# The adapter's up-projection: high and low halves side by side in the stationary tile

**Profiler page.** The page is one execution under the profiler, slowest core; times in us unless marked ns, Lnnn a source line. Parts: engine busy times, 40 slices in busy tenths (PEclk is TensorE's granted clock), DMA queues, the critical chain, the costliest instruction groups (busy, mean ns, idle before and its releaser), DMA issues.

```text
span 835.7 us, 14010 instructions
## 1 busy us (share of the span) xinstructions
PE 794.8 (95%) x4082; PEld 666.6 (80%) x4083; DVE 529.7 (63%) x916; ACT 269.9 (32%) x485; POOL 297.4 (36%) x254
## 2 busy tenths in 40 slices
PE   3899999999999999999999999999999999999964
PEld 2678888888888888888888888888888888888854
DVE  5974575756657575666757566575755667575566
ACT  4444333232232323323233333223332323332221
POOL 3325233442423334243333514333351433332152
PEclk9999999999999999999999999999999999999996
DMA  7351122040312303031130303113030310403130
GB/s 208 125 176 53 38 76 76 27 126 1 112 38 66 84 25 116 9 108 43 43 108 25 105 21 99 51 39 112 25 100 25 98 53 32 121 12 93 48 115 25
DMA packets 46870, 59.74 MB, mean 71 GB/s; under 512 B 7278, under 2 KB 32252, under 8 KB 46844
## 3 DMA queue, kind: packets, MB, share of 16 engines
q1 hardware_dynamic: 46844, 59.41, 24.2%
HBM read 51.00 MB, written 8.39 MB: 71 GB/s over the span
## 4 chain that ended last, share of the span: by engine, by line
PE 83%; DVE 10%; ACT 3%; issue 1%; DMA 1%; POOL 1%; SPq 0%; DVEq 0%; ACTq 0%; POOLq 0%
PE bank L406 22%; PE bank L401 21%; PE bank L402 21%; PE bank L545 7%; DVE x1p L1074 4%; PE bank L569 4%; DVE x L1070 2%; PE bank L555 2%; ACT x1p L724 2%; PE bank L577 2%; PE bank L496 1%; PE bank L522 1%; DMA x<-in_weights 1%; PE bank L526 1%; PE bank L523 1%
## 5 line engine op out<-in xcount | busy, mean ns | idle before, releaser
L956 DVE SCALAR_TENSOR_TENSOR hp<-bank,hp 128x512 fp32r<-128x512 f32 x128 | 88.0, 688 | 67.1 <-ACT hp L742 66.6
L742 ACT ACTIVATE hp<-bank 128x512 fp32r<-128x512 f32 x128 | 76.1, 595 | 156.0 <-PE bank L406 155.7
L1268 POOL TENSOR_TENSOR y<-x,adds 128x512 f32<-128x512 f32 x31 | 39.8, 1285 | 216.4 <-DVE x L1002 216.4
L401 PE MATMUL bank<-x1p,w_wi 128*128 128x512 f32 x256 | 100.8, 394 | 0.0
L406 PE MATMUL bank<-x1p,w_wi 128*128 128x512 f32 x256 | 100.7, 393 | 0.0
L402 PE MATMUL bank<-x1p,w_wi 128*128 128x512 f32 x256 | 100.7, 393 | 0.0
L406 PE MATMUL bank<-hp,w_wo 128*128 128x512 f32 x256 | 100.6, 393 | 0.0
L402 PE MATMUL bank<-hp,w_wo 128*128 128x512 f32 x256 | 100.2, 392 | 0.0
L401 PE MATMUL bank<-hp,w_wo 128*128 128x512 f32 x256 | 100.1, 391 | 0.0
L1284 POOL TENSOR_TENSOR y<-y,gains 128x512 f32<-128x512 f32 x31 | 40.1, 1295 | 121.3 <-DVE y L1055 118.9
L1244 POOL TENSOR_TENSOR x1p<-x_in,x1p 128x1024 fp32r<-128x1024 f32 x15 | 36.1, 2404 | 99.1 <-ACT x1p L724 99.1
(11 more groups left out here) (170 smaller groups left out, 1691.9 us busy)
## 6 DMA issues: line engine op xcount, KB each, us to landing
adds<-in_prof_adds SPq DMA_DIRECT2D x124, 128.0 KB, 2.9
x_in<-in_xT SPq DMA_DIRECT2D x16, 512.0 KB, 4.2
out_rows<-y SPq DMA_DIRECT2D x32, 256.0 KB, 2.4
sub_bias<-in_sub_b SPq DMA_DIRECT2D x124, 64.0 KB, 2.5
gains<-in_prof_g SPq DMA_DIRECT2D x124, 64.0 KB, 2.5
y<-in_weights SPq DMA_DIRECT2D x5, 512.0 KB, 3.5
x<-in_weights SPq DMA_DIRECT2D x5, 512.0 KB, 3.4
adds<-in_weights SPq DMA_DIRECT2D x5, 512.0 KB, 3.4
```

Of the source, the lines that this page charges most:

```text
L401: nc.tensor.matmul(bank, w(0), x(0), start=first, stop=False)
L742: nc.scalar.activation(hp[:, m % 2, 0, :], h_bank[m % 2][:, :], ACT.Relu).then_inc(h_hi, 1)
L956: V.scalar_tensor_tensor(out=hp[:, m % 2, 1, :], in0=h_bank[m % 2][:, :], scalar=0.0, in1=f32(hp[:, m % 2, 0, :]), op0=ALU.max, op1=ALU.su ...
L1268: G.tensor_tensor(y[:, half, :].rearrange("p (t c) -> p t c", c=D), x3v, bases_of[own][:, :, 0:D], ALU.add).then_inc(y_base, 1)
```

**Timings so far.**

| what | value |
|---|---|
| measured time | 837.16 us, median of 3 runs (836.69 to 838.5) |
| span of the profiled execution | 835.7 us |
| TensorE (PE) busy | 794.8 us, 95% |
| VectorE (DVE) busy | 529.7 us, 63% |
| ScalarE (ACT) busy | 269.9 us, 32% |
| GpSimd (POOL) busy | 297.4 us, 36% |
| chain that ended last | PE 83%, DVE 10%, ACT 3% |
| granted TensorE clock | 9 tenths or more in all slices but the last |
| one GpSimd add of 128x512 f32 (L1268), mean | 1285 ns |
| two ScalarE copies of 64x512 out of PSUM (L724), each, mean | 592 ns |

**Task.**

```python
x = x + low_rank(x, lang)              # L0
x = x + mlp_with_experts(x, expert)    # L1, hidden size 1024
x = x + x @ W_sub[expert].T + b_sub    # L2
# L3, with x as "hidden" and one profile per row of 64 tokens
z = relu(hidden @ down_w[profile] + down_b[profile])      # 64 x 128
y = hidden + z @ up_w[profile] + up_b[profile]            # 64 x 256
y = (y - mean(y)) * rsqrt(var(y) + 1e-5) * ln_g[profile] + ln_b[profile]
x = x + y
```

**Change tried.** In `y_of` a row's stationary tile holds the high part in columns 0 to 63 and the low part in columns 64 to 127. It is passed over the high and the low weights, eight passes for a half. Each row then leaves two partial sums in different halves of the partitions. Even and odd rows go to different banks. VectorE adds the partial sums that lie on their own partitions, in two operations of 64x512; ScalarE copies the others across to `y_other`; GpSimd adds `y_other` to `y`. `x3_of` of the second half moves behind `hidden(5)`, and on VectorE `stat` of the first half moves behind `x3_` of the second. The cut diff leaves out declarations, the destination of `zt`, and most of the last block's own code.

```diff
-        zpad = sb("zpad", [P, 2, HR * P], F32R)
+        z2p = sb("z2p", [P, HR * 2 * SEQ], F32R)
+        y_other = sb("y_other", [P, PAIRS * D])
...
-        y_bank, last_y_bank = [banks[5], banks[6]], [banks[5], banks[6]]
+        y_bank, last_y_bank = [(banks[5], banks[7]), (banks[6], banks[7])], [(banks[5], banks[6]), (banks[0], banks[1])]
...
# TensorE: y_of
-                pe.wait_ge(zt_hi, 2 * blk + half + 1)
-                for t in range(PAIRS):
-                    for r in (2 * t, 2 * t + 1):
-                        mm_hi_rows(*operands(r), r % 2 == 0)
-                    if t == 0:
-                        pe.wait_ge(zt_lo, 2 * blk + half + 1)
-                    for r in (2 * t, 2 * t + 1):
-                        last = mm_lo_rows(*operands(r), r % 2 == 1)
+                pe.wait_ge(zt_hi, 2 * blk + half + 1)
+                pe.wait_ge(zt_lo, 2 * blk + half + 1)
+                for r in range(HR):
+                    both = z2p_own[own][:, r, :, :].rearrange("p s c -> p (s c)")
+                    bank = bank_of[half][r % 2][:, (r // 2) * D:(r // 2 + 1) * D]
+                    for part in range(2):
+                        last = nc.tensor.matmul(bank, both, w_up[:, part, bass.ds(ps[r] * D, D)], start=part == 0, stop=part == 1)
                 last.then_inc(y_psum, 1)
+            def y_taken(done):
+                pe.wait_ge(y_own, done)
+                pe.wait_ge(y_moved, done)
# TensorE: step
                     pe.wait_ge(t1_masked, n + 1)
+                    y_taken(2 * blk_t)
                     x3_of(blk_t, 0, experts_of(blk_t, 0))
...
-                    pe.wait_ge(y_rows, 2 * blk_t)
                     x3t(blk_t, 0)
...
                     y_of(blk_t, 0, ps)
+                hidden(n, par, 5)
+                if tail:
+                    y_taken(2 * blk_t + 1)
                     x3_of(blk_t, 1, es)
-                hidden(n, par, 5)
                 outputs(n, 4)
                 if tail:
-                    pe.wait_ge(y_rows, 2 * blk_t + 1)
                     x3t(blk_t, 1)
...
                 hidden(n, par, 7)
                 if tail:
+                    if front:
+                        pe.wait_ge(x1_full, 2 * blk_f + 2)
                     y_of(blk_t, 1, ps)
# ScalarE
+            def y_move(blk, half, own=0, bank_of=y_bank):
+                if not own:
+                    act.wait_ge(y_rows, 2 * blk + half)
+                act.wait_ge(y_psum, 2 * blk + half + 1)
+                even, odd = bank_of[half]
+                copy(y_other_own[own][0:SEQ], even[SEQ:P, :])
+                copy(y_other_own[own][SEQ:P], odd[0:SEQ, :]).then_inc(y_moved, 1)
# ScalarE: step
                     zt(blk_t, 0)
-                    x3_lo(blk_t, 1)
+                    y_move(blk_t, 0)
                 h(n, 5)
...
                 if tail:
+                    x3_lo(blk_t, 1)
                     x3t(blk_t, 1)
...
                 h(n, 7)
+                if tail:
+                    y_move(blk_t, 1)
# VectorE: y_
-                V.tensor_tensor(y[:, half, :], bank_of[half][:, :], y[:, half, :], ALU.add).then_inc(y_rows, 1)
+                even, odd = bank_of[half]
+                V.tensor_tensor(y[0:SEQ, half, :], even[0:SEQ, :], y[0:SEQ, half, :], ALU.add)
+                V.tensor_tensor(y[SEQ:P, half, :], odd[SEQ:P, :], y[SEQ:P, half, :], ALU.add).then_inc(y_own, 1)
# VectorE: step
                     zt(blk_t, 0)
                     y_(blk_t, 0)
-                    stat(blk_t, 0)
-                    x3_(blk_t, 1)
                 h(n, 5)
...
                 if tail:
+                    x3_(blk_t, 1)
+                    stat(blk_t, 0)
                     dve.wait_ge(y_stats, 2 * blk_t + 1)
                     x3t(blk_t, 1)
# GpSimd
-            G.memset(f32(zpad[:, :, :]), 0.0)
...
+            def add_moved(blk, half, own=0):
+                pool.wait_ge(y_own, 2 * blk + half + 1)
+                pool.wait_ge(y_moved, 2 * blk + half + 1)
+                G.tensor_tensor(y[:, half, :], y[:, half, :], y_other_own[own], ALU.add).then_inc(y_rows, 1)
# GpSimd: step
                     base(blk_t, 0)
+                    add_moved(blk_t, 0)
                     base(blk_t, 1)
-                    for half in range(2):
-                        inverse_deviation(blk_t, half)
-                        finish(blk_t, half)
+                    inverse_deviation(blk_t, 0)
+                    finish(blk_t, 0)
+                    add_moved(blk_t, 1)
+                    inverse_deviation(blk_t, 1)
+                    finish(blk_t, 1)
# the last tail
-                pool.wait_ge(h_psum, 8 * BLOCKS)
-                G.memset(f32(zpads[1]), 0.0).then_inc(pads_cleared, 1)
```

More of the change, by code:

```diff
@@ L143, in build @@
                    for v in (x2p[:, :], x1p[:, 0, 0, :, :].rearrange("p k t -> p (k t)"))]
-        zpads = [zpad[:, :, :], t1p[:, :, :]]
+        z2p_own = [v.rearrange("p (r s c) -> p r s c", s=2, c=SEQ) for v in (z2p[:, :], t1p[:, 0, :])]
+        y_other_own = [y_other[:, :], x1[:, 1, 1, :]]
         z_of_own = [t2f[:, :], tf[:, :]]
@@ L196, in build @@
         y_base, x3_base = sem("y_base"), sem("x3_base")
-        y_psum, y_rows, y_stats, y_moments = sem("y_psum"), sem("y_rows"), sem("y_stats"), sem("y_moments")
+        y_psum, y_own, y_moved = sem("y_psum"), sem("y_own"), sem("y_moved")
+        y_rows, y_stats, y_moments = sem("y_rows"), sem("y_stats"), sem("y_moments")
         var_eps, y_rstd, y_norm, y_gained, out_rows = sem("var_eps"), sem("y_rstd"), sem("y_norm"), sem("y_gained"), sem("out_rows")
         bias_landed, adds_landed, gains_landed = sem("bias_landed"), sem("adds_landed"), sem("gains_landed")
-        pads_cleared, last_landed = sem("pads_cleared"), sem("last_landed")
+        last_landed = sem("last_landed")
         last_gained, last_rows = sem("last_gained"), sem("last_rows")
@@ L266, in half_tokens, with z_part @@
             return x1[:, par, k, half * HT:(half + 1) * HT].rearrange("p (t r c) -> p t r c", r=2, c=SEQ)
-        def pad_z(part, own):
-            return zpads[own][:, part, :].rearrange("p (r c) -> p r c", c=P)[:, :, 0:SEQ]
+        def z_part(part, own):
+            return z2p_own[own][:, :, part, :]
         def z_parts(t, own, two):
@@ L518, in x2_cols @@
                 last.then_inc(x2_psum, 1)
[L520 to L532, removed]
             def experts_of(blk, half):
@@ L704, in last_tail @@
                 last_outputs(blk)
-                pe.wait_ge(y_rows, 2 * blk)
+                y_taken(2 * blk)
                 for half in range(2):
@@ L789, in zt @@
             def zt(blk, half, own=0):
-                if own:
-                    act.wait_ge(pads_cleared, 1)
-                else:
+                if not own:
                     act.wait_ge(y_psum, 2 * blk + half)
                 act.wait_ge(zt_biased, 2 * blk + half + 1)
-                nc.scalar.activation(pad_z(0, own), zb_of_own[own].rearrange("p (r c) -> p r c", c=SEQ),
+                nc.scalar.activation(z_part(0, own), zb_of_own[own].rearrange("p (r c) -> p r c", c=SEQ),
                                      ACT.Relu).then_inc(zt_hi, 1)
+            def y_move(blk, half, own=0, bank_of=y_bank):
+                if not own:
+                    act.wait_ge(y_rows, 2 * blk + half)
[3 more added lines that the diff above has]
+                copy(y_other_own[own][SEQ:P], odd[0:SEQ, :]).then_inc(y_moved, 1)
             def x_hi(blk, par):
@@ L899, in last_tail @@
                     zt(blk, half, half)
+                for half in range(2):
+                    y_move(blk, half, half, last_y_bank)
             steps(act, step, last_tail)
@@ L1029, in zt @@
                 dve.wait_ge(zt_hi, 2 * blk + half + 1)
-                V.scalar_tensor_tensor(out=pad_z(1, own), in0=zb_of_own[own].rearrange("p (r c) -> p r c", c=SEQ),
-                                       scalar=0.0, in1=f32(pad_z(0, own)), op0=ALU.max, op1=ALU.subtract).then_inc(zt_lo, 1)
+                V.scalar_tensor_tensor(out=z_part(1, own), in0=zb_of_own[own].rearrange("p (r c) -> p r c", c=SEQ),
+                                       scalar=0.0, in1=f32(z_part(0, own)), op0=ALU.max, op1=ALU.subtract).then_inc(zt_lo, 1)
             def y_(blk, half, bank_of=y_bank):
@@ L1203, in last_tail @@
                 y_(blk, 0, last_y_bank)
+                y_(blk, 1, last_y_bank)
                 stat(blk, 0)
@@ L1206, in last_tail @@
                 aggregate(0)
-                y_(blk, 1, last_y_bank)
+                dve.wait_ge(y_moments, 2 * blk + 1)
                 stat(blk, 1)
@@ L1304, in step @@
                     base(blk_t, 0)
+                    add_moved(blk_t, 0)
                     base(blk_t, 1)
-                if tail:
-                    for half in range(2):
-                        inverse_deviation(blk_t, half)
-                        finish(blk_t, half)
+                    inverse_deviation(blk_t, 0)
[3 more added lines that the diff above has]
```

(5 more changed lines are left out.)

**Predicted.** TensorE, 95% busy, was taken to bound the kernel through its order of passes. The sum was 837.2 - 5 (first half's saving) + 25 and 20 (two new waits) + 3 (last tail) = 880 us, range 866 to 890 us.

**Effect.** Slower: a run takes 6.2% more time than it did.

The changed kernel takes 888.79 us (median of 4 runs, 887.74 to 893.29) where the kernel before took 837.67 us in the same session. The ratio is 1.0617, with a 95% interval of 1.059 to 1.0644: 51 us slower.

The account below looks back on a forecast made before the run.

Parts of the forecast that it names:

- The subject map's rows come too late for their transposes: Second half's transposes: 3.7 us lag, 2.06 us cover; TensorE waits about 1.65 us in each of 15 tails, 25 us.
- The second half's y chain grew and stands ahead of TensorE's next operands on VectorE: `t1lo` behind second half's `stat`: 2.2 us later, so TensorE waits about 1.45 us in 14 steps, 20 us.
- The saving in the first half: First half's `y_of`: four fewer passes save 0.45 us, less 0.1 us for z's low part; some 5 us over 15 tails.
- The saving in the second half: Second half's `y_of`: 0.45 us saved is worth nothing, as TensorE already waits 0.42 us for x1's low half.
- The last block: Last tail, at the kernel's end: the longer chain costs about 3 us.

**Why the prediction was right.**

The forecast was 880 us (866 to 890), slower with 0.95. The measured time is 888.8 us, inside the range, 1 us below its upper end and 9 us above the likeliest value. The change cost 51 us, and two waits of TensorE account for 46 us of it: 1.68 us in each of 15 steps for the rows of the subject map, and 1.51 us in each of 14 for an operand held up by the adapter's second half. Each was also measured by itself, 30 us and 22 us, and these two add up to the whole cost.

- **The subject map's rows come too late for their transposes (forecast 25 us, measured 25 us).** The map of the tail's second half was moved behind hidden(5), so that one `outputs` of 2.06 us, and no longer a `hidden` as well, stood between the map and the transposes of its result. The forecast wait was 1.65 us a step, the measured one 1.68 us (outputs(4) up to the transposes: 2.06 us before, 3.75 after). The order alone does it: the kernel before, with nothing changed but the place of the map and of the ScalarE and VectorE work that goes with it, took 866.8 us beside 836.6. The wait is somewhat longer there, 1.84 us a step. The order was also not free to choose: with the map put back ahead of hidden(5) in the changed kernel, the wait for y's PSUM banks adds 1.82 us a step and the kernel takes 904.5 us. Now that y fills two banks in each half, map and y share one.
- **The second half's y chain grew and stands ahead of TensorE's next operands on VectorE (forecast 20 us, measured 21 us).** VectorE's add of y became two operations and GpSimd's add of 1.29 us follows; `stat` waits for it. The forecast was a wait of 1.45 us a step at hidden(0), measured 1.51 us; the handovers around GpSimd's add, put at 0.2 us, took about 0.1 us (483.03 to 483.12, and 484.41 to 484.44). Without ScalarE's copies and GpSimd's add (that part of the sum left out) the kernel took 867.2 us, 21.6 us less, and hidden(0) was back at 2.20 us. The mechanism was told too narrowly: the forecast had the low half of t1, behind `stat`, as what waits. With that half computed ahead of `stat` the kernel took 890.7 us, no less: the same 1.5 us came up at the next product, whose operand t2 stands behind `normalize` and `h(0)`. The late y chain holds every operand behind it in VectorE's order. With t2 ahead of `normalize` too, both waits went, but the output's store left later, and behind it on the sync engine the load of the next block's input. ScalarE waited for that input with the map's rows behind it in its order, and the transposes of the first half waited up to 2.9 us; the kernel took 917.0 us.
- **The saving in the first half (forecast -5 us, measured about +1 us): this step missed.** The prediction had four passes fewer at 0.113 us each, 0.45 us, less 0.1 us for waiting on the low part of z. Eight passes took 1.11 us where twelve had taken 1.38: 0.137 us each, so 0.27 us was saved. And the piece ahead of them grew by 0.33 us. In one step the pass ahead began at 457.34, so that TensorE could have gone on at 457.57; the low part of z was ready at 457.65, and the passes began at 457.90. Saving and wait cancel: 2.16 + 1.38 us before, 2.49 + 1.11 after.
- **The saving in the second half is worth nothing (right).** Its 0.29 us went whole into the wait for the low half of x1: t1 took 2.06 us before and 2.37 after.
- **The last block (forecast +3 us for its longer chain, measured +1.5 us there and +1.4 us ahead of it).** The chain itself was mis-sized: VectorE adds y of both halves before any statistics, so the first half's trip over GpSimd overlaps with the second half's adds, and from the relu of z to the end it takes 16.5 us instead of 15.0. The sum comes out at 2.9 us only because of something the forecast did not have: the second half's y chain of the block before stands ahead of t2 here too, and TensorE waited 2.28 us for t2 where it had waited 0.26 us. That part is luck.
- **The rest, which the sum did not have,** is small: the map after its new wait 0.10 us a step longer, `z_of` 0.07 us longer, the first half's transposes 0.17 us earlier.

Of the 9 us between forecast and measurement, the first half's saving is 6 us; the rest are small terms of both signs.

Whether the two waits could be taken away together, with the eight passes kept, was not tried. One more `hidden` ahead of the transposes took their wait away (2.12 us instead of 3.75), but the kernel still took 882.5 us, since the following product now stood too near to its own operand.

Two pages of the Trainium skill bear on this. "GPSIMD Engine Reference" (3.1 Elementwise, side-by-side cycle accounting) has a two-operand fp32 add on GpSimd at 1.96 times VectorE's time; its figures are for 2048 elements, and the trace comes near the ratio at 512, with 1.29 us for 128x512 on GpSimd and 0.68 us on VectorE for an add of the same shape, 1.9 times. "TensorE: Matmul & The Clock Gate" (Wait — 56ns, not 53.3ns?) puts back-to-back matmuls at N over 2.4 GHz plus about 2.5 ns, which gives an estimate of 109 ns for 256 columns; the map's passes at 113 ns come near it, and the new `y_of` passes at 137 to 139 ns do not.

**What to carry to other kernels.**

Where every engine works through a fixed order, passes saved on the busiest engine are worth what lies behind them: read first which wait follows the saved piece, and whether what it waits for starts from an earlier event. Count a longer path over helper engines by everything that stands behind it, in the order of each engine that waits for it, stores and loads too; taking the first victim out only hands the wait to the next. When a piece is moved, compare the lag of its result with the passes that still cover it: here 3.7 us of lag over 2.06 us of cover cost 25 us, and was in the trace before the change.

**What the runs showed of the hardware.**

- A pass of 256 columns whose weights' address comes from a register took 0.114 to 0.116 us in the kernel before (the map, sixteen passes in 1.83 to 1.85 us on average), but 0.137 to 0.139 us in the new `y_of` (eight passes in 1.09 to 1.11 us on average), in both halves, though the second half's came with no idle time of TensorE ahead of them. It is not the number of passes: the eight of `z_of` in the second half took 0.93 us in the same kernel, 0.116 us each, and their operand had been ready for 1.8 us (468.99 to 470.79). In both halves of `y_of` the operand was ready only about 0.25 us before the first pass (457.65 and 457.90, 476.95 and 477.21). That the issue of the passes had no lead in the queue would fit this; it was not isolated.
- GpSimd's add of 128x512 took 1.79 to 1.81 us in the 14 steps where VectorE worked out t1's low half beside it, and 1.29 us in the kernel after, where VectorE waited for it. VectorE's work, put beside the add to fill the wait, lengthened the add by 0.5 us.
- TensorE's granted clock fell from full speed to half behind idle times that are short beside the kernel: with the map put back ahead of hidden(5), the map took 2.12 to 2.24 us in seven steps, at a granted clock of 1.00, and 3.04 to 3.47 us in six, at 0.52 to 0.63, after waits of 1.57 to 1.80 us in both groups. The length of the wait alone does not decide it. In the kernel before with the map moved alone, waits of 1.53 to 1.90 us stood ahead of the transposes in 13 steps, and the clock was granted at 1.00 in every stretch of 2 us from 100 to 830 us; so it was in the changed kernel from 100 to 860 us, with waits of 1.43 to 1.50 us there. What decides it stays open. The Trainium skill, "TensorE: Matmul & The Clock Gate" (What's actually happening), has a clock that is 1.2 GHz by default and released to 2.4 GHz by activity; the 0.50 that was granted after these waits is that lower level.
